# Block attention: the keys of two heads on row halves of the array, products of opposite heads issued as couples

### Which function is being tuned?

```python
q, k = (_rope(q), _rope(k))
kmean = k.reshape(B, NC, C, H, D).mean(axis=2)          # chunks of 32 keys
gate = jnp.einsum('bshd,bnhd->bhsn', q, kmean)
gate = jnp.where(future[None, None], NEG, gate)
gate = jnp.where(self_blk[None, None], -NEG, gate)
_, topk_idx = jax.lax.top_k(gate, TOPK)                 # 4 chunks for each query
sel = jax.nn.one_hot(topk_idx, NC, dtype=jnp.bool_).any(axis=-2)
allowed = jnp.take(sel, q_chunk, axis=-1)
allowed = allowed & causal[None, None]
scores = jnp.einsum('bshd,bthd->bhst', q, k) * scale
scores = jnp.where(allowed, scores, NEG)
p = jax.nn.softmax(scores, axis=-1)
o = jnp.einsum('bhst,bthd->bshd', p, v)
```

### What does the change do?

- The key tile holds 8 pairs in place of 16 heads: two heads of a pair on partitions 0 to 63 and 64 to 127. No zeros are written into it, and one ScalarE copy of 128 partitions replaces two of 64.
- A score product contracts over the 64 rows of its head (`r`). First- and second-pass products are issued as couples, the one on rows 0 to 63, the other on rows 64 to 127, then the second-pass mask, then the first-pass mask; both masks use all 128 rows.
- Each fill now belongs to one head: 6 in the first pass as before (the first two hold two query tiles of one head, in place of one tile of two heads), 6 in the second pass in place of 5.
- Maxima of a fill with two tiles are two instructions. `causal` and `clear_future` on GpSimd do nothing in this kernel.

```diff
-            KTs = sb(ctx, "b_KT", [P, 2, HH, T], F32R)
+            KTs = sb(ctx, "b_KT", [P, 2, NPR, T], F32R)
...
-                    pool.memset(KTs[HR:P, :, 0:HH:2, :].bitcast(F32), 0.0).then_inc(s_g3, 1)
...
-                    dve.memset(KTs[0:HR, :, 1:HH:2, :].bitcast(F32), 0.0)
...
-            FILL1 = [(0, (0, 1)), (1, (0, 1)), (2, (0,)), (2, (1,)), (3, (0,)), (3, (1,))]
-            FILL2 = [(0, (0,), ((0, 0),)), (T, (0,), ((1, 0), (3, T - P))),
-                     (0, (1,), ((0, 0),)), (T, (1,), ((1, 0), (3, T - P))),
-                     (2 * T, (0, 1), ((2, 0),))]
+            FILL1 = [(tiles, a) for tiles in ((0, 1), (2,), (3,)) for a in range(2)]
+            FILL2 = [(c0, a, blocks) for c0, blocks in ((0, ((0, 0),)), (T, ((1, 0), (3, T - P))), (2 * T, ((2, 0),)))
+                     for a in range(2)]
...
-                return (s - 3) // 2 if s % 2 else (s - 4) // 2, 0 if s % 2 else 2
+                return (s - 3) // 2 if s % 2 else (s - 4) // 2, 0 if s % 2 else N2 // 2
...
-                    for k, a in enumerate(heads):
-                        pe.matmul(o[:, k, :], QT[:, p, i * P:wd], KT[:, 2 * p + a, 0:wd], start=(k == 0), stop=True,
+                    r = slice(HR * a, HR * (a + 1))
+                    at = 0
+                    for i in tiles:
+                        wd = P * (i + 1)
+                        pe.matmul(first_bank(p, n)[:, at:at + wd], QT[r, p, i * P:wd], KT[r, p, 0:wd], start=(at == 0), stop=True,
                                   skip_group_check=True)
...
+                def first_mask(p, n):
+                    tiles, a = FILL1[n]
+                    k = len(tiles)
+                    o = first_bank(p, n)[:, 0:(2 * k - 1) * P] if k > 1 else first_bank(p, n)[:, P * tiles[0]:P * (tiles[0] + 1)]
+                    pe.matmul(o.rearrange("p (m t) -> p m t", t=P)[:, 0:2 * k - 1:2], tri[:, :],
+                              identb[:, None, :].broadcast_to([P, k, P]),
                               start=False, stop=True, skip_group_check=True).then_inc(s_s1, 1)
...
+                    for j, c0 in blocks:
+                        o = bank[:, sbank[(N2 * p + n) % 2], c0:c0 + T - P * j]
+                        mm = pe.matmul(o, K[r, q, j * P:(j + 1) * P], Q[r, q, j * P:T],
+                                       start=(c0 == 0), stop=True, skip_group_check=True)
...
+                def passes(p, n1, q, n2):
+                    if w.score:
+                        first_pass(p, n1)
+                    if w.finish if q < 0 else w.score:
+                        second_pass(q, n2)
+                    if w.score:
+                        first_mask(p, n1)
...
-                    if w.score:
-                        first_pass(p, b2)
-                    if (w.finish if q < 0 else w.score) and n:
-                        second_pass(q, 2)
+                    passes(p, b2, q, n)
...
-                    for a in range(2):
-                        r = slice(HR * a, HR * (a + 1))
-                        cp = act.activation(KTn[r, 8 * f + a:8 * f + 7 + a:2, i * P:(i + 1) * P],
-                                            (T1 if f else T2)[r, :].rearrange("p (k t) -> p k t", k=4), ACT.Copy)
-                    cp.then_inc(s_tk, 1)
+                    act.activation(KTn[:, 4 * f:4 * f + 4, i * P:(i + 1) * P],
+                                   (T1 if f else T2).rearrange("p (k t) -> p k t", k=4), ACT.Copy).then_inc(s_tk, 1)
...
-                    dve.tensor_reduce(negmax[:, p % 2, i, heads[0]:heads[0] + len(heads)],
-                                      bank[:, rbank[use % 2], 0:wd * len(heads)].rearrange("p (h w) -> p h w", w=wd),
-                                      AX_X, ALU.max, negate=True).then_inc(s_mx, 1)
+                    at = 0
+                    for i in tiles:
+                        wd = P * (i + 1)
+                        mx = dve.tensor_reduce(negmax[:, p % 2, i, a:a + 1], bank[:, rbank[use % 2], at:at + wd],
+                                               AX_X, ALU.max, negate=True)
+                        at += wd
+                    mx.then_inc(s_mx, 1)
```

More of the change, by code:

```diff
@@ L1191, in block_attention @@
              s_qkv, s_rp, s_vh, s_ga, s_one, s_rot, s_lo, s_cp, s_qt, s_km, s_gt, s_gm, s_top, s_sel, s_tq, s_tqs, s_tk,
-             s_s1, s_mx, s_mr, s_mt, s_mts, s_s2, s_e2, s_pv, s_ot, s_ott, s_on,
+             s_s1, s_mx, s_mr, s_mt, s_mts, s_s2, s_e2, s_cz, s_pv, s_ot, s_ott, s_on,
              s_sq, s_mse, s_rms, s_og, s_gT, s_gTs, s_fo, s_xo, s_gate, s_dve) = sems
@@ L1270, in _ @@
                     pool.wait_ge(s_rstd, 1)
-                    pool.memset(KTs[HR:P, :, 0:HH:2, :].bitcast(F32), 0.0).then_inc(s_g3, 1)
-                    pool.wait_ge(s_g3, 1)
                     pool.memset(rows[:, :, MROW:HR].bitcast(F32), 0.0).then_inc(s_g3, 1)
@@ L1275, in _ @@
                     pool.memset(unit[:, :], 1.0)
-                    pool.wait_ge(s_g3, 2)
+                    pool.wait_ge(s_g3, 1)
                     pool.memset(rows[:, 0:HH, MROW:MROW + 2].bitcast(F32), 1.0)
@@ L1440, in turn_rows, with first_bank @@
                     mm.then_inc(s_tq, 1)
+                def first_bank(p, n):
+                    return bank[:, rbank[(USES1 * p + (n + 1 if n else 0)) % 2], :]
                 def first_pass(p, n):
                     pair = first_pair + p
-                    i, heads = FILL1[n]
+                    tiles, a = FILL1[n]
                     if n == 2:
@@ L1454, in first_pass @@
                         pe.wait_ge(s_tk, w.qm * (2 * NT))
-                    use = USES1 * p + (n + 1 if n else 0)
-                    wd = P * (i + 1)
-                    o = bank[:, rbank[use % 2], 0:wd * len(heads)].rearrange("p (h w) -> p h w", w=wd)
-                    for k, a in enumerate(heads):
-                        pe.matmul(o[:, k, :], QT[:, p, i * P:wd], KT[:, 2 * p + a, 0:wd], start=(k == 0), stop=True,
-                                  skip_group_check=True)
-                    pe.matmul(o[:, :, P * i:wd], tri[:, :], identb[:, None, :].broadcast_to([P, len(heads), P]),
+                    r = slice(HR * a, HR * (a + 1))
[3 more added lines that the diff above has]
+                        pe.matmul(first_bank(p, n)[:, at:at + wd], QT[r, p, i * P:wd], KT[r, p, 0:wd], start=(at == 0), stop=True,
+                                  skip_group_check=True)
+                        at += wd
+                def first_mask(p, n):
+                    tiles, a = FILL1[n]
+                    k = len(tiles)
+                    o = first_bank(p, n)[:, 0:(2 * k - 1) * P] if k > 1 else first_bank(p, n)[:, P * tiles[0]:P * (tiles[0] + 1)]
+                    pe.matmul(o.rearrange("p (m t) -> p m t", t=P)[:, 0:2 * k - 1:2], tri[:, :],
+                              identb[:, None, :].broadcast_to([P, k, P]),
                               start=False, stop=True, skip_group_check=True).then_inc(s_s1, 1)
@@ L1478, in second_pass @@
                     q = p % NPR
-                    _, heads, blocks = FILL2[n]
+                    _, a, blocks = FILL2[n]
+                    r = slice(HR * a, HR * (a + 1))
                     if n == 0:
@@ L1483, in second_pass @@
                         pe.wait_ge(s_e2, u - 1)
[L1484 to L1493, removed]
-                              skip_group_check=True).then_inc(s_s2, 1)
+                    for j, c0 in blocks:
+                        o = bank[:, sbank[(N2 * p + n) % 2], c0:c0 + T - P * j]
+                        mm = pe.matmul(o, K[r, q, j * P:(j + 1) * P], Q[r, q, j * P:T],
+                                       start=(c0 == 0), stop=True, skip_group_check=True)
+                    k = len(blocks)
+                    o = bank[:, sbank[(N2 * p + n) % 2], :].rearrange("p (m t) -> p m t", t=P)[:, 0:3 * k - 2:3]
+                    pe.matmul(o, identb[:, :], tri[:, None, :].broadcast_to([P, k, P]), start=False, stop=True,
+                              skip_group_check=True).then_inc(s_s2, 1)
+                def passes(p, n1, q, n2):
[5 more added lines that the diff above has]
+                        first_mask(p, n1)
                 def values(g, tiles):
@@ L1573, in tensor_part @@
                         turn_maximum(p - 1)
-                    if w.score:
-                        first_pass(p, b2 + 1)
+                    passes(p, b2 + 1, q, n + 1)
                     if w.score and s in (8, 12) or w.finish and s == 0:
                         values(s // 4 - 2, (2, 3))
-                    if w.finish if q < 0 else w.score:
-                        second_pass(q, 3 if n else 0)
                     if (i := due(w, s, 0)) is not None:
                         project(i)
-                    if w.score:
-                        first_pass(p, b2 + 2)
+                    passes(p, b2 + 2, q, n + 2)
                     if w.add and s == 1:
@@ L1591, in tensor_part @@
                         values(s // 4 - 1, (0, 1))
```

(34 more changed lines are left out.)

### What did one profiled run look like?

How to read it: one execution, slowest core, us unless ns; L and a number is a source line. 1 busy time by engine, 2 the same in 40 slices (tenths; PEclk the granted TensorE clock), 3 DMA queues, 4 the chain that set the end, 5 groups by cost and what they waited for, 6 DMA issues and landing times. The chain is left out here.

```text
span 1264.7 us, 21454 instructions
## 1 busy us (share of the span) xinstructions
PE 972.2 (77%) x6296; PEld 698.1 (55%) x6296; DVE 807.7 (64%) x3760; ACT 634.2 (50%) x1331; POOL 404.8 (32%) x512
## 2 busy tenths in 40 slices
PE   3578867799047789888889888898898885598980
PEld 2356655688025465565556555665566653467870
DVE  2899973534365586677786877868768663553342
ACT  2445442387014365664666656757557563123860
POOL 1444326324632110241411412414115032227044
PEclk9788988799566698998989989989899898578995
DMA  8800001577300000000000000000000000416854
GB/s 261 242 1 2 1 2 62 167 249 231 100 11 0 1 1 1 2 1 2 1 2 1 2 3 2 2 1 1 1 1 2 1 1 1 144 36 229 284 175 133
DMA packets 70650, 74.55 MB, mean 59 GB/s; under 512 B 6905, under 2 KB 66434, under 8 KB 70530
## 3 DMA queue, kind: packets, MB, share of 16 engines
q1 hardware_dynamic: 64386, 56.33, 13.8%
q0 software_dynamic: 6144, 16.79, 4.2%
HBM read 38.23 MB, written 34.87 MB: 58 GB/s over the span
## 5 line engine op out<-in xcount | busy, mean ns | idle before, releaser
L1797 DVE TENSOR_REDUCE b_negmax<-b_bank 128x1 f32<-128x384 f32 (+3 forms) x384 | 227.7, 598 | 157.5 <-PE b_bank L1462 152.0
L1669 ACT ACTIVATE b_PT<-b_bank 128x512 f32<-128x512 f32 x320 | 189.0, 599 | 145.4 <-PE b_bank L1493 140.2
L1460 PE MATMUL b_bank<-b_KT,b_QT 128*128 128x128 f32 (+3 forms) x512 | 192.2, 417 | 35.7 <-ACT b_QT L1653 16.7
L1489 PE MATMUL b_bank<-b_QT,b_KT 128*128 128x512 f32 (+3 forms) x512 | 160.1, 375 | 0.4 <-ACT b_PT L1669 0.4
L1907 POOL TENSOR_TENSOR b_rot<-b_rotA,b_rotB 128x256 f32<-128x256 f32 x32 | 23.3, 729 | 351.3 <-DVE b_rotB L1734 345.2
L1460 PEld LDWEIGHTS b_bank<-b_KT,b_QT 128*128 128x128 f32 x512 | 94.8, 206 | 55.6 <-DVE b_negmax L1797 22.5
L1437 PE MATMUL b_bank<-b_identr,b_rows 128*128 128x128 f32 x512 | 93.4, 313 | 35.9 <-DVE b_rows L1785 34.1
L507 DVE COPY f_w_now<-f_w 128x512 f32 x124 | 54.5, 440 | 87.5 <-PE f_bank L355 41.8
L1437 PEld LDWEIGHTS b_bank<-b_identr,b_rows 128*128 128x128 f32 x512 | 78.5, 221 | 44.3 <-DVE b_rows L1785 21.7
L1927 POOL TENSOR_TENSOR b_rms<-b_ms,minus_half 128x16 f32<-128x16 f32 x32 | 92.4, 2901 | 27.7 <-DVE b_ms L1850 27.7
L1489 PEld LDWEIGHTS b_bank<-b_QT,b_KT 128*128 128x128 f32 x512 | 89.3, 204 | 21.6 <-issue 16.2
(11 more groups left out here) (272 smaller groups left out, 2116.5 us busy)
## 6 DMA issues: line engine op xcount, KB each, us to landing
f_xs<-sorted_x SPq DMA_DIRECT2D x28, 512.0 KB, 7.8
sorted_y<-f_xs SPq DMA_DIRECT2D x28, 512.0 KB, 7.4
sorted_x<-zeros SPq DMA_DIRECT2D x14, 512.0 KB, 6.1
f_w<-in_L_ffn_Wrt_up_dram SPq DMA_DIRECT2D x32, 128.0 KB, 2.8
f_w<-in_L_ffn_Wrt_down_dram SPq DMA_DIRECT2D x32, 128.0 KB, 2.9
x<-ttn_a_hidden_states_dram SPq DMA_DIRECT2D x4, 512.0 KB, 5.4
out_dram<-x SPq DMA_DIRECT2D x4, 512.0 KB, 4.6
f_xs<-sorted_x SPq DMA_DIRECT2D x4, 384.0 KB, 9.5
```

What stands on the lines that cost most here:

```text
L1460: pe.matmul(o[:, k, :], QT[:, p, i * P:wd], KT[:, 2 * p + a, 0:wd], start=(k == 0), stop=True, skip_group_check=True)
L1489: pe.matmul(o, K[:, 2 * q + a, j * P:(j + 1) * P], Q[:, q, j * P:T], start=(len(at) == 1), stop=True, skip_group_check=True)
L1669: act.activation(PT[:, r0:r0 + len(heads), c0:c0 + wd], bank[:, sbank[(N2 * p + n) % 2], 0:wd * len(heads)].rearrange("p (h w) -> p h w", ...
L1797: dve.tensor_reduce(negmax[:, p % 2, i, heads[0]:heads[0] + len(heads)], bank[:, rbank[use % 2], 0:wd * len(heads)].rearrange("p (h w) -> ...
```

### What were the times without the change?

| | before |
|---|---|
| time, median of 3 runs | 1270.98 us (1264.89 to 1271.35) |
| profiled execution, its own time | 1266.43 us |
| its span | 1264.7 us |
| mean granted TensorE clock | 0.870 |
| PE busy over the span | 972.2 us (77%) |
| DVE busy | 807.7 us (64%) |
| ACT busy | 634.2 us (50%) |
| POOL busy | 404.8 us (32%) |
| PE / DVE / ACT busy, 500 to 600 us | 88.05 / 71.30 / 59.77 us |
| the same, 700 to 800 us | 85.22 / 76.84 / 61.47 us |
| DVE's maxima waiting for TensorE, 400 to 1000 us | 135.6 us, 143 times |

### Faster or slower?

Change in run time: +8.7%.

The kernel became slower: 1377.16 us (median of 4 runs, 1373.09 to 1388.91) against 1268.28 us (4 runs, 1264.89 to 1271.35), a ratio of 1.0874 with a 95% interval of 1.0796 to 1.0952. The profiled execution has a span of 1378.1 us, and the mean granted clock of TensorE fell from 0.870 to 0.788.

The account below looks back on a forecast made before the run. TensorE was taken to bound the steady stretch of some 660 us, VectorE a close second; the stage ending at about 605 us, 55 less, and 5 us from dropped zeroing gave 1210 us, 8 times in 10 within 1170 to 1255.

Parts of the forecast that it names:

- The clock: Block attention's steady stretch: TensorE bounds it, busy 88.18 of 100 us at granted clock 0.95, VectorE close second at 75.40.
- The overlap: Score products: a first-pass product on one row half runs beside a second-pass product on the other, as value products do.
- The size of the gain: Score products of both passes: 2816 columns streamed in place of 5120, about 0.55 of 352 us stays, TensorE gives up 155.
- The end of the sum: Steady stretch: ends with VectorE busy for 0.85, about 605 us, 55 us less; its busy floor about 495 + 19 us.
- The masks and the maxima: Added work in the stage: 64 more masks, 17 us on TensorE; maxima split by width, 19 us on VectorE.
- The coupled waits: Couples: a first-pass mask stands behind a second-pass product that waits for an exponential; included in the 605 us, no own size.
- The stage's start: Start of the stage: zeroing of the keys' unused halves, 6.88 us on VectorE, goes, giving 5 us more.
- The other side: Couples: halves don't overlap because full-array masks stand between; with added masks, maxima and waits about 1290 us; chance of slower 0.13.

### Why was the prediction wrong?

I forecast 1210 us, within 1170 to 1255, and faster with a chance of 0.79; the kernel took 1377 us against 1268.

The main cause is that with score products on 64 rows of the array TensorE ran at its lower clock, 1.2 GHz, for much of the stage: 341 us of 767 between the first maximum and the last exponential, before 88 of 643. By the matmuls that it started per us at either clock (3.82 and 6.23), the added time at the lower clock cost some 98 of the 124 us by which the stage grew, an estimate. With everything else of the change kept and the products put back on 128 rows, the stage had 145 us at the lower clock, the granted clock from 800 to 900 us was 0.91 in place of 0.73 (0.95 before), and the kernel took 1323.2 us in place of 1377. That is 4.5 of the 8.7 points. The other 4.2 are smaller costs of the change that stay on full rows: 1.6 for the coupled order and 2.6 for the one-head fills and the new places of the second-pass products; a part of these may come through the clock too. The split depends on the order in which the steps are undone: with each product followed by its own mask, in place of couples, the row halves alone cost 272 us (1577.9 us against 1305.9 on full rows).

- The clock. I said that TensorE bounds the stage and VectorE is a close second. In the main that held, but I took the granted clock of 0.95 as given, and the sum had no term for it. This is the step that failed. The work per microsecond fell by a fifth (623 to 501 matmuls in 100 us) with TensorE as busy as before. Idle time, as the profile shows it, does not explain this: with the 64-row products no longer in couples TensorE was busy for 97.97 of 100 us at a clock of 0.70, and the kernel took 1578 us. The switches to 128-row masks do not either: with both masks left out the half-row kernel took 1366.8 us at 0.751 over the span, the full-row one 1267.1 at 0.849. And 384 added 128-row matmuls on zeros raised the change's clock from 0.788 to 0.836 at the same time, 1380 us. The Trainium skill, TensorE: Matmul & The Clock Gate, Part 1 (What's actually happening), ties the granted clock to how busy TensorE has lately been; by the profile's busy time that rule does not give these clocks. What the chip itself takes for busy no run here shows.
- The overlap. I said that row halves run at once if they behave as the value products do. Right: both products of a couple start at the same time. The Trainium skill, on the same page, Part 3 (The mechanism), says that matmuls on different row groups overlap; the trace agrees.
- The size of the gain. I took the busy time of the products, 352 us, scaled it by columns, and had TensorE give up 155 us. This term failed too. Records of matmuls overlap: they are 0.48 us long, but 0.32 us apart. At full clock two 512-wide fills went from 0.72 us to 0.55 us up to the next matmul, and to 0.65 us up to the next couple, because each change between 64 and 128 rows costs 0.11 us or more. By 0.07 us for each of 384 couples that is 27 us at best, in place of 155. Against the same couples on full rows, 0.65 us as well, nothing is left: at full clock both kernels started 6.2 matmuls per us.
- The end of the sum. I had TensorE relieved so far that the stage would end at VectorE busy for 0.85, in 605 us, 55 less. That share came from no row. VectorE was busy for 63.87 of 100 us, where it had been 75.40, and its maxima waited for TensorE longer (200.5 us from 400 to 1000 us in place of 135.6). I had also read TensorE's idle time before as mostly a wait for maxima. From 500 to 1000 us TensorE waited 23 us for the maxima and their split into two rows, 24 us for the rows with the chosen chunks and 12 us for ScalarE.
- The masks and the maxima. I counted 17 us for 64 more masks and 19 us for the maxima. These were no great matter: the second-pass masks' busy time grew by 18.2 us (86.6 to 104.8), the maxima's by 9.7 us (227.7 to 237.4), as two of one fill overlap (0.62 us together).
- The coupled waits. I named them (a first-pass mask behind a second-pass product that waits for an exponential) and left them inside the forecast for the stage. On full rows the coupled order costs about 20 us (1323.2 against 1305.9), although the couple takes less time on TensorE at full clock.
- The stage's start. I gave 5 us to the zeroing that goes; the setup became 6.3 us shorter. Right.
- The other side. The strongest way that I saw was that the halves don't overlap, since full-row masks stand between the couples, at 1290 us. They did overlap, but the changes to and from the masks' rows took most of what that gave, and the clock took the time 87 us beyond 1290: of the ways to lose, the larger one was missing.

How much of the 2.6 points is fills and how much is place stays open, and so does what in a 64-row product the clock answers to: the rows left unused, or the time that the changes of row count take from the array.

### What carries over to other kernels?

Before packing products into parts of the array, look at the granted clock: TensorE time saved by work on half the rows can be more than lost when the clock falls, and a kernel at 0.95 has only one way to go. Price a matmul by the distance to the next one's start, not by its recorded length. Count the changes between row counts into the price, both ways, and keep matmuls of different row counts apart. When the clock is what was lost, busy time looks unchanged, and it is the instructions per window that show it.

### What did the hardware show unexpectedly?

- A kernel with score products on 64 rows has TensorE at its lower clock even where the profile shows it busy without a gap (5.00 of 5 us busy at 0.50, three windows in a row), and 128-row matmuls on zeros between them raise the clock again (0.788 to 0.836): more work, the same time (1380.0 against 1377.2 us).
- A 128-row matmul behind a 64-row product starts 0.11 us later than behind a 128-row one (0.43 against 0.32 us, 512 wide, full clock), and the way back costs as much or more: behind a 128-wide mask the next 64-row product starts after 0.15 us, a full-row one after 0.03; behind a projection 512 wide it is 0.52 against 0.03 us (medians at full clock, the same couples on half and on full rows).
- VectorE's four normalising instructions took 9.05 us beside GpSimd's 6.92 us memset of the key tile, and 2.37 us once that memset was gone.
